# The gate's product and its tanh moved to earlier steps, and a new order of the engines' steps, in a pipelined delta-rule attention layer

**Profile.** How to read it: one execution, slowest core, us unless ns; L and a number is a source line. 1 busy time by engine, 2 the same in 40 slices (tenths; PEclk the granted TensorE clock), 3 DMA queues, 4 the chain that set the end, 5 groups by cost and what they waited for, 6 DMA issues and landing times. The chain is left out here.

```text
span 2720.0 us, 97858 instructions; the slowest of 8 cores (2699.4 to 2720.0 us)
## 1 busy us (share of the span) xinstructions
PE 2179.5 (80%) x39440; PEld 1403.2 (52%) x39440; DVE 1728.6 (64%) x4996; ACT 1705.0 (63%) x5043; POOL 965.5 (35%) x1671
## 2 busy tenths in 40 slices
PE   3868888878788888878788788888788787888788
PEld 2435555555555555555455555555455555555553
DVE  4746667676675667666566666666576666666633
ACT  1357676676766677676666767676676767676611
POOL 1024443344433443344234433444244433444300
PEclk9867788888887688887778888888888888887789
DMA  3000000000000000000000000000000000000100
GB/s 121 1 12 14 2 15 3 15 3 2 15 3 15 2 15 3 15 2 3 16 2 15 2 15 3 15 3 3 16 2 15 3 15 3 15 3 3 66 2 35
DMA packets 16305, 34.84 MB, mean 13 GB/s; under 512 B 2528, under 2 KB 5472, under 8 KB 15456
## 3 DMA queue, kind: packets, MB, share of 16 engines
q1 hardware_dynamic: 15552, 27.10, 3.1%
q10 hardware_dynamic: 288, 1.31, 0.1%
HBM read 26.05 MB, written 2.36 MB: 10 GB/s over the span
## 5 line engine op out<-in xcount | busy, mean ns | idle before, releaser
L1559 DVE TENSOR_TENSOR h_keys<-h_keys,h_decay_up 128x512 f32<-128x512 f32 x384 | 328.4, 855 | 233.1 <-PE h_ps_prods L875 232.2
L779 PE MATMUL h_ps_kv<-yT,wqkv 128*128 128x512 f32 x512 | 346.3, 792 | 28.0 <-ACT h_keys L1109 27.2
L875 PE MATMUL h_ps_prods<-h_keys 128*32 128x16 f32 (+1 forms) x11776 | 251.9, 198 | 127.4 <-issue 32.5
L875 PEld LDWEIGHTS h_ps_prods<-h_keys 128*32 128x32 f32 x11776 | 200.0, 119 | 287.0 <-issue 213.6
L792 PE MATMUL h_ps_kv<-yT,wqkv 128*128 128x512 f32 x520 | 328.6, 720 | 8.4 <-PEq L84 5.6
L702 POOL TENSOR_TENSOR h_del<-h_u,h_del 128x512 f32<-128x512 f32 x64 | 81.7, 1276 | 562.4 <-DVE h_del L1499 562.4
L665 POOL TENSOR_TENSOR h_sq_kk<-h_keys 128x512 f32<-128x512 f32 x64 | 74.6, 1166 | 498.9 <-ACT h_keys L1117 498.9
L1280 ACT COPY h_w<-h_ps_chain 128x128 f32<-128x128 f32 x256 | 68.1, 266 | 266.4 <-PE h_ps_chain L972 265.1
L960 PE MATMUL h_ps_chain<-h_S,h_keys 128*128 128x128 f32 x480 | 121.7, 338 | 99.3 <-DVE h_S L1602 74.7
L684 POOL TENSOR_TENSOR h_hid<-h_feat,w 128x256 f32<-128x256 f32 x192 | 132.5, 690 | 147.5 <-DVE h_feat L1439 133.4
L1393 DVE SCALAR_TENSOR_TENSOR h_v<-h_raw,h_convw,h_v 128x512 f32<-128x512 f32 x192 | 172.0, 896 | 3.6 <-ACT h_v L1109 3.4
(11 more groups left out here) (239 smaller groups left out, 5700.9 us busy)
## 6 DMA issues: line engine op xcount, KB each, us to landing
wqkv<-in_wq SPq DMA_DIRECT2D x17, 256.0 KB, 2.7
wqkv<-in_wk SPq DMA_DIRECT2D x17, 256.0 KB, 3.2
wqkv<-in_wv SPq DMA_DIRECT2D x17, 256.0 KB, 4.3
yT<-in_wo SPq DMA_DIRECT2D x1, 4096.0 KB, 15.2
f_x<-in_x SPq DMA_DIRECT2D x3, 1024.0 KB, 10.9
ffn_w<-in_ffn_w SPq DMA_DIRECT2D x1, 1024.0 KB, 7.1
bwT_kept<-bwT SPq DMA_DIRECT2D x1, 1024.0 KB, 3.9
x<-in_x SPq DMA_DIRECT2D x1, 1024.0 KB, 15.9
```

The source lines that it names most:

```text
L779: mm = pe.matmul(out[:, :], M["wqkv"][:, n % 2, x, t * P:(t + 1) * P], M["yT"][:, t, i * TT:(i + 1) * TT], start=(t == 0), stop=(t == sh.k ...
L875: mm = pe.matmul(out, M["k"][:, i % 4, u * P + rows.start:u * P + rows.stop], right[:, :, u * per + first:u * per + first + n, 1, :], star ...
L1559: dve.tensor_tensor(kk, kk, both_decays(dl, l), ALU.mult).then_inc(Sm["scaled"], 1)
```

**Starting point.**

- median of 3 runs: 2712.67 us (2711.14 to 2717.54)
- profiled execution, its own time: 2721.78 us
- span of its slowest core: 2720.0 us (cores 2699.4 to 2720.0)
- granted TensorE clock, cores 0 to 7: 0.829 to 0.854 of full speed
- TensorE matmul busy: 2179.5 us, 80%
- VectorE busy: 1728.6 us, 64%
- ScalarE busy: 1705.0 us, 63%
- GpSimd busy: 965.5 us, 35%
- 16 slots between two ends of VectorE's last common step: 703.4 to 1319.1 us, 38.5 us each

**Computes.**

```python
q, k, v = short_conv(x @ Wq.T), short_conv(x @ Wk.T), short_conv(x @ Wv.T)   # conv of 4 taps, then silu
e = k @ Wsv.T - v                       # three statistics s of e, v_hat and v
beta = sigmoid(mlp_b(s)); amp = mlp_a(s)
g = -exp(A_log) * softplus(amp * k / norm(k) + dt_bias)
def step(S, t):
    S = S * exp(g[t])[..., None]
    delta = (v[t] - kn[t] @ S) * beta[t]
    S = S + kn[t][..., None] * delta[..., None, :]
    return S, (qn[t] * scale) @ S
gate = x @ Wg1.T @ Wg2.T + bg2
o = rms_norm(o) * norm_w * sigmoid(gate)
out = o @ Wo.T
```

**Change tried.** The output gate's product (`gate_rows`) moves on TensorE from late in the slot to just behind the queries' projection, its tanh (`gate_tanh`) on ScalarE from ahead of the square roots to ahead of the silus, and the gate's place in the list of the wide banks with it. The steps of TensorE, ScalarE and VectorE get another order; GpSimd's order and every instruction's work stay as they are.

```diff
--- before.py
+++ after.py
@@ -340,8 +340,8 @@
         clear(nc, S.values())
 
 
-WIDE = (("qc", "project"), ("q", "project"), ("kT", "inverse"), ("vT", "project"), ("vhat", "project"),
-        ("bc_a", "mix"), ("bc_c", "mix"), ("gate", "finish"), ("oT", "finish"))
+WIDE = (("qc", "project"), ("q", "project"), ("gate", "finish"), ("kT", "inverse"), ("vT", "project"), ("vhat", "project"),
+        ("bc_a", "mix"), ("bc_c", "mix"), ("oT", "finish"))
 XQ, XK, XV = range(3)
 
 CONV = ((XQ, 0), (XK, 0), (XQ, 1), (XK, 1), (XK, 2), (XQ, 2), (XV, 0), (XV, 1), (XV, 2))
@@ -1022,59 +1022,59 @@
                     project_next_keys(-1, t)
             for j in range(slots):
                 project_q_carry(j)
+                out_products(j, 0)
                 project(j, XQ)
-                out_products(j, 0)
                 read_state(j, 0)
-                out_products(j, 1)
+                gate_rows(j)
                 products(j, 0)
                 level_x(j, 1)
+                grow(j, 1)
+                products(j, 1)
+                solve(j, 0)
                 project(j, XV, range(0, 2))
-                products(j, 1)
-                grow(j, 1)
                 project(j, XV, range(2, 3))
-                out_products(j, 2)
-                solve(j, 0)
-                level_x(j, 2)
                 products(j, 2)
                 write_state(j, 0)
+                out_products(j, 1)
                 project(j, XV, range(3, sh.kt))
-                read_state(j, 1)
+                turn_k(j)
+                level_x(j, 2)
+                out_products(j, 2)
                 products(j, 3)
                 grow(j, 2)
+                read_state(j, 1)
+                project_next_keys(j, 0)
                 solve(j, 1)
-                turn_k(j)
-                project_next_keys(j, 0)
+                level_x(j, 3)
                 write_state(j, 1)
-                level_x(j, 3)
+                grow(j, 3)
+                turn_v(j)
+                level_x(j, 4)
+                read_state(j, 2)
+                predict(j)
+                out_products(j, 3)
+                spread(j, "bc_a", 1, bc_a)
+                grow(j, 4)
                 products(j, 4)
-                grow(j, 3)
-                out_products(j, 3)
-                read_state(j, 2)
-                level_x(j, 4)
-                turn_v(j)
-                predict(j)
-                spread(j, "bc_a", 1, bc_a)
+                solve(j, 2)
                 out_products(j, 4)
-                grow(j, 4)
+                level_x(j, 5)
                 project_next_keys(j, 1)
+                grow(j, 5)
+                write_state(j, 2)
                 out_products(j, 5)
-                level_x(j, 5)
+                products(j, 5)
+                read_state(j, 3)
+                token_sums(j)
                 project_next_keys(j, 2)
-                products(j, 5)
-                solve(j, 2)
-                token_sums(j)
-                write_state(j, 2)
-                read_state(j, 3)
-                out_products(j, 6)
                 spread(j, "bc_c", 0, bc_c)
-                gate_rows(j)
-                grow(j, 5)
                 products(j, 6)
+                turn_o(j)
                 solve(j, 3)
                 level_x(j, 6)
                 write_state(j, 3)
+                out_products(j, 6)
                 project_next_keys(j, 3)
-                turn_o(j)
                 grow(j, 6)
 
         @block.scalar
@@ -1324,50 +1324,50 @@
                 a.then_inc(Sm["o_norm"], 1)
 
             for j in range(slots):
-                take_q_carry(j)
                 take_raw(j, XQ)
-                take_raw(j, XK)
                 start_n(j)
                 take_x(j, 1)
+                take_raw(j, XK)
+                finish_root(j)
+                take_q_carry(j)
+                take_w(j, 0)
                 hidden_silu(j)
+                take_raw(j, XV)
                 take_n(j, 1)
-                take_w(j, 0)
-                finish_root(j)
-                take_raw(j, XV)
                 take_x(j, 2)
-                take_w(j, 1)
+                gate_tanh(j)
                 silu_of(j, XK)
                 silu_of(j, XQ)
+                square_q(j)
+                take_k(j)
                 take_n(j, 2)
-                beta_exp(j)
+                take_w(j, 1)
                 take_x(j, 3)
-                take_k(j)
                 silu_of(j, XV)
                 exp_log_tables(j)
+                beta_exp(j)
+                take_v(j)
+                normed(j)
+                take_x(j, 4)
                 take_n(j, 3)
-                take_v(j)
-                square_q(j)
-                take_x(j, 4)
                 square_values(j)
                 soft_abs(j)
                 take_n(j, 4)
                 soft_exp(j)
                 take_x(j, 5)
+                soft_log(j)
                 soft_relu(j)
-                normed(j)
                 take_w(j, 2)
-                soft_log(j)
                 square_predictions(j)
                 error_magnitudes(j)
+                take_n(j, 5)
                 decays(j)
+                square_errors(j)
                 take_w(j, 3)
-                take_n(j, 5)
-                square_errors(j)
-                gate_tanh(j)
+                take_x(j, 6)
                 square_roots(j)
-                take_x(j, 6)
+                take_n(j, 6)
                 o_squares(j)
-                take_n(j, 6)
 
         @block.vector
         def _(dve):
@@ -1669,60 +1669,60 @@
                     dve.tensor_copy(M["half_bgh"][:, :], column(M["half_bg"], h + head_of("finish", j))).then_inc(Sm["fin_cols"], 1)
 
             for j in range(slots):
+                turn_n(j, 0)
+                pick(j, 0)
                 head_columns(j)
-                turn_n(j, 0)
-                conv_tap(j, XQ, 0)
                 scale_up(j, 0)
                 right_side(j, 0)
-                pick(j, 0)
+                finish_var(j)
+                conv_tap(j, XQ, 0)
+                conv_tap(j, XK, 0)
                 scale_up(j, 1)
+                conv_tap(j, XQ, 1)
                 turn_n(j, 1)
-                finish_var(j)
                 pick(j, 1)
-                conv_tap(j, XK, 0)
-                second_layer(j)
-                conv_tap(j, XQ, 1)
+                conv_tap(j, XK, 1)
+                finish_scale(j)
+                conv_tap(j, XK, 2)
                 scale_up(j, 2)
                 new_state(j, 0)
-                finish_scale(j)
-                conv_tap(j, XK, 1)
+                conv_tap(j, XQ, 2)
                 pick(j, 2)
-                conv_tap(j, XK, 2)
-                conv_tap(j, XQ, 2)
+                second_layer(j)
+                conv_tap(j, XV, 0)
+                conv_tap(j, XV, 1)
                 right_side(j, 1)
+                turn_n(j, 2)
+                conv_tap(j, XV, 2)
                 logits(j)
-                conv_tap(j, XV, 0)
-                turn_n(j, 2)
-                pick(j, 3)
-                conv_tap(j, XV, 1)
-                scale_up(j, 3)
-                conv_tap(j, XV, 2)
                 new_state(j, 1)
                 turn_n(j, 3)
+                scale_up(j, 3)
                 coefficients(j)
-                scale_up(j, 4)
                 right_side(j, 2)
-                pick(j, 4)
+                pick(j, 3)
                 decay_logits(j)
                 turn_n(j, 4)
                 errors(j)
                 soft_delta(j)
+                pick(j, 4)
+                scale_up(j, 4)
+                new_state(j, 2)
+                pick(j, 5)
+                turn_n(j, 5)
                 scale_up(j, 5)
-                pick(j, 5)
-                new_state(j, 2)
-                take_sums(j)
                 softplus(j)
                 right_side(j, 3)
                 scaled_keys(j)
-                turn_n(j, 5)
-                decayed_keys(j)
+                gated(j)
+                take_sums(j)
                 scale_up(j, 6)
                 add_out(j)
-                pick(j, 6)
+                decayed_keys(j)
                 new_state(j, 3)
                 take_o(j)
+                pick(j, 6)
                 features(j)
-                gated(j)
 
     clear(nc, Sm.values())
```

**Effect.** Run time went down by 9.1%.

The changed kernel takes 2468.27 us (median of 4 runs, 2465.74 to 2470.33) against 2715.11 us before: ratio 0.909, 95% interval 0.9072 to 0.9108, or 247 us less. The forecast was 2673 us, 2600 to 2740: the right way, a sixth of the size.

What follows compares the result with a forecast made beforehand. The prediction took chains passing between engines in fixed order, one through ScalarE, to bound a 38.5 us slot, not any engine's busy time. Loads leaving gave -58 us, the gate's waits +18 us, net -40 us: 2673 us, range 2600 to 2740.

Steps and rivals of the forecast that it cites:

- a third of the loads' 2.57 us reaching the end: ScalarE's table loads leaving the chain, 2.57 us a slot: 0.9 us a slot reaches the end, -58 us over 64 slots.
- the gate's waits: TensorE waiting for the early gate product's weights: some 12 us in the tail, 2 us after each body's start, +18 us.
- The loads that go: On ScalarE: beta's exponential's load (60, 77.0 us), most reloads before the values' silu (73, 93.7 us), 15 root loads (19.2 us).
- Whether tanh needs a load beside the silus: In a head's finishing slot: no row showed whether tanh shares silu's table; else it pays a load and a silu reload.
- The risk that did not come: At a slot's start, TensorE's waits unfilled by the values' projection: 1.5 us more a slot, 2790 us; slower overall had 0.19.

**Why the prediction had the direction right and the size wrong.**

**The main cause.** The kernel became 247 us faster by two things together: no table load is left on ScalarE between the values' convolution and their silu, and the steps of TensorE, VectorE and ScalarE stand in an order that turns this into time. Neither does it alone. With the two loads of 1.28 us gone in each of 64 slots but otherwise the old order, the kernel took 2690.43 us, 25 us less than before. In the new order with two loads put back ahead of the values' silu, and no step moved, it took 2711.98 us, as long as the kernel before (ratio 0.999, 0.9963 to 1.0017). With both it takes 2468.27 us. And the place decides, not ScalarE's sum of time: the same two loads where ScalarE waits for a projection anyway gave 2492.51 us.

**The step that failed: a third of the loads' 2.57 us reaching the end, 0.9 us a slot, and nothing for the new order itself.** No single size fits the first term. In the old order the same loads were worth 25 / 64 = 0.4 us a slot; VectorE then waited 100.7 us for beta's exponential, which stood later. In the new order two loads ahead of the silu are worth 244 / 64 = 3.8 us a slot. The order itself stood in the sum only through the gate's waits; once the two loads are gone it is worth 222 us (2690.43 to 2468.27 us), the gate's earlier place and the root's and the tanh's loads included. The waits of the kernel before, such as TensorE's 28.4 us for the values' silu, could not tell this: there the values' convolution ended so late that only 0.98 of the 2.57 us of loads lay behind it, as the mean of 64 slots.

**What the run with two loads back leaves open.** It has 2.44 us of loads between the convolution and the silu, so it prices a worse place than the one that the loads had. The new order with beta's exponential alone at its old place was not run. With the whole of ScalarE's old list in the new order the kernel took 2947.18 us, so there too the order gave nothing while these loads were in it.

**Why 3.8 us for 2.57 us.** All that stands behind the turning of the values (L852, a transposition on TensorE) in TensorE's list comes later with it: TensorE waited there 167.3 us in 64 slots with the loads back, 10.0 us without. Then the clock adds its part. With the loads back the granted clock fell from 1.00 to 0.50, from 2.4 to 1.2 GHz, during this wait or within 1.0 us of its end in 63 of 64 slots, and in the changed kernel in 4. In one slot TensorE waited 2.73 us and then ran eight products of 128 columns in 1.91 us instead of 1.06. Over the run, the loads cost 141.3 us of TensorE's idle time (417.0 to 558.3 us) and 100.5 us of its busy time (2049.7 to 2150.2 us) for the same instructions. The Trainium skill tells in "TensorE: Matmul & The Clock Gate", What's actually happening, of the same two levels and that idleness brings the lower one; the trace agrees, with 0.50 behind the wait. The prediction had no term for the clock. VectorE waited too, 185.1 us for beta's exponential instead of 29.0 us. But where its path meets TensorE's, at the spread of the first coefficients, TensorE came 1.2 us after VectorE was ready (mean of 64 slots), so there TensorE's path set the time.

**The direction.** It came out right partly by luck: the loads that the sum counted gave 25 us in the old order, and the early gate, counted as a loss of 18 us, was a gain.

**The loads that go were named rightly.** Beta's exponential, the reload ahead of the values' silu and the root's load went. Whether tanh needs a load beside the silus was left open: it does not (16 loads before, 1 after).

**The gate's waits stood at the places named, were larger than expected, and were no net loss.** Some 12 us in the tail and 2 us in each of three bodies were expected, 18 us in all. TensorE waited 47.4 us for the gate's weights: 17.9 us in the tail and 8.6 to 11.1 us in each body. From VectorE's last common step to the end the kernel takes 185.7 us instead of 170.3. Yet with the gate's product, its tanh and its bank back at the late place the kernel took 2498.92 us, 31 us more: the tail was shorter by 15.6 us, but each slot that finishes a head took 36.7 us instead of 33.1, and VectorE waited 88.5 us for the late tanh in 16 slots.

**The risk that did not come.** The values' projection was said to be missed as a filler of TensorE's waits at a slot's start, 1.5 us more a slot. The 2790 us given for it are not the sum of its own terms: 2673 and 64 times 1.5 make 2769 us. Those waits came to little: over the run TensorE waited 42.1 us for ScalarE ahead of growing the inverse, 30.0 us before, and 82.0 us for VectorE ahead of products, 87.3 us before. The slots that project queries became 7.4 us shorter. The wait that this leaves is ScalarE's, 150.8 us for the projection, and most of it is slack: two loads a slot put there, 165 us, cost 24 us.

**A wait's size is not its worth.** VectorE's 127.9 us of waiting for the queries, in the kernel before, looked like a large piece of what the new order took away. With that one step, the queries' first convolution tap, moved behind the first scaling of the keys in the old order, the kernel took 2724.71 us (ratio 1.0048), and VectorE's wait ahead of scaling the keys was 131.5 us larger instead.

**What stays open.** Which of the other moved steps make the new order able to use the missing loads was not taken apart. ScalarE's new list among the old lists of the others took 2970.29 us, its old list among the new ones 2947.18 us; so ScalarE's list and the others' fit only together, and no single step was shown to carry it.

**What to carry to other kernels.**

Where several engines run fixed lists of steps against each other, price a saved load or step by the order that it will stand in: a run of the new order with only that cost put back gives its worth, here 244 us where the old order gave 25. Put it back at the very place that it had, or the price is that of another place. Group ScalarE's functions by table, and keep what table loads are left at places where ScalarE waits anyway. On a chain that TensorE waits for, count the slower clock behind the wait beside the wait itself.

**What was not expected of the hardware.**

- With TensorE waits of 2.6 us each, 64 of them and 167.3 us in all, the granted clock fell to 0.50 during the wait or within 1.0 us of its end in 63 cases, and the matmul busy time of the run was 100.5 us larger.
- A table load took 1283 ns at each place, and the function behind it began 1.29 us after the load's start (948.89 to 950.18 us). The Trainium skill's "ScalarE: Activation LUTs", What ACT_TABLE_LOAD costs, gives the same ~1283 ns for the load and a drain beside it, ~2.66 us for a switch; in this trace two loads in a row took 2.58 us from the first's start to the silu's, so the measurement decides for 1.29 us each.
